# Channel ranges of a conv / k-means / EM kernel taken row block by row block, and three convolution steps of the second image placed inside the k-means loop

## What was changed

DVE takes the range of each row block of each tile as soon as ACT has raised `conv_done` for that step (two reductions of 128x512 into `lo_step` and `hi_step`), and `k_means` reduces the eight values of each tile. The two convolution steps ahead of the Gram loop are gone. In their place three steps (16, 17 and 18) are issued in pieces: PE's loop over the iterations is written out, and after the `kt` matmuls of iteration `it` come the taps from 27 it / 11 to 27 (it + 1) / 11 rounded down, that is 2, 2, 3, 2, 3, 2, 3, 2, 3, 2, 3 taps. Steps 16, 17 and 18 thus end in the iterations 3, 7 and 10 (counted from 0). Stage 1 leaves out step 18 too. ACT, POOL and SP have the same instructions as before.

```diff
--- before.py
+++ after.py
@@ -150,6 +150,8 @@
 
         lo = sb("lo", [P, TILES])
         hi = sb("hi", [P, TILES])
+        lo_step = sb("lo_step", [P, TILES, S])
+        hi_step = sb("hi_step", [P, TILES, S])
         xnorm = sb("xnorm", [P, 2, TILES, P])
         xnormT = sb("xnormT", [P, 2, TILES * P])
         gram = sb("gram", [P, TILES, TILES * P])
@@ -344,9 +346,11 @@
                         eng.tensor_scalar(taps[:, kt, n, :], sel, wd[:, kt, k:k + 1], None, ALU.mult)
             eng.drain().then_inc(taps_ready[t], 1)
 
-        def made_early(j, phase):
-
-            return isinstance(j, int) and j == 1 and phase == "start"
+        EARLY = 3
+
+        def made_early(j, t, u, h):
+
+            return isinstance(j, int) and j == 1 and t == 0 and 2 * u + h < EARLY
 
         def load(eng, b, t, s, h):
             eng.dma_start(xin[:, h, :, 1:XR + 1, :].rearrange("c i r w -> c i (r w)"),
@@ -631,24 +635,26 @@
             for free in free_from_start["tensor"]:
                 pe.sem_inc(free)
 
-            def conv_taps(j, t, u, h, phase, do_out):
+            def conv_taps(j, t, u, h, do_out, first=0, last=len(TAPS)):
 
                 g = STEPS * j + S * t + 2 * u + h
                 o = g - 2 * STEPS
-                pe.wait_ge(x_in[h], 8 * (STEPS * j + S * t) + 16 * u + 16)
-
-                pe.wait_ge(conv_taken, g + 2 if do_out else g + 1)
+                if first == 0:
+                    pe.wait_ge(x_in[h], 8 * (STEPS * j + S * t) + 16 * u + 16)
+                    pe.wait_ge(conv_taken, g + 2 if do_out else g + 1)
                 acc = conv_sum(do_out, h)
                 if isinstance(j, int) and j == 0:
                     pe.wait_ge(taps_ready[t], 1)
-                for n, (ky, kx) in enumerate(TAPS):
+                for n in range(first, last):
+                    ky, kx = TAPS[n]
                     if ky == 0 and TAPS[n - 1][0] != 0:
                         pe.wait_ge(halo, g + 1)
                     for i in range(2):
                         half = acc[G * i:G * (i + 1)]
                         mm = pe.matmul(half[:, :, 1:] if kx == 0 else half, taps[:, 2 * t + i, n, :],
                                        tap_input(h, i, ky, kx), start=n == 0, stop=n == len(TAPS) - 1)
-                mm.then_inc(conv_ps, 1)
+                if last == len(TAPS):
+                    mm.then_inc(conv_ps, 1)
 
             def means(bank, p, weights, blocks):
 
@@ -681,8 +687,6 @@
                     m.then_inc(km_g[h], 1)
 
                 ROUNDS = CHUNKS // 2
-                for h in range(2):
-                    conv_taps(1, 0, 0, h, "start", False)
                 turn(0, 0, first=True)
                 turn(0, 1, first=True)
                 gram_product(0, 0, first=True)
@@ -709,7 +713,15 @@
                 def all_ones(t):
                     return ones[:, :]
 
-                with pe.Fori(0, KM_ITERS + 1) as it:
+                def early_taps(it):
+                    done, goal = (len(TAPS) * EARLY * n // (KM_ITERS + 1) for n in (it, it + 1))
+                    while done < goal:
+                        step, first = divmod(done, len(TAPS))
+                        last = min(len(TAPS), first + goal - done)
+                        conv_taps(1, 0, step // 2, step % 2, False, first, last)
+                        done += last - first
+
+                for it in range(KM_ITERS + 1):
                     pe.wait_ge(km_dve, 2 * it + 1)
                     for a in range(TILES):
                         m = over_channels(PS_SMALL, K * a, lambda t: gram[:, t, a * P:(a + 1) * P], member)
@@ -717,6 +729,7 @@
                     over_channels(PS_T + 1, 0, all_ones, member).then_inc(km_pe, 1)
                     pe.wait_ge(km_dve, 2 * it + 2)
                     over_channels(PS_T, 0, all_ones, kt).then_inc(km_pe, 1)
+                    early_taps(it)
                 n = 2 * (KM_ITERS + 1)
                 pe.wait_ge(km_dve, n + 1)
                 over_channels(PS_SMALL, 0, all_ones, member).then_inc(km_pe, 1)
@@ -804,8 +817,8 @@
                                           start=q == 0, stop=q == GROUPS - 1)
                         m.then_inc(em_blk, 1)
 
-                    if do_conv and not made_early(j, phase):
-                        conv_taps(j, t, u, h, phase, do_out)
+                    if do_conv and not made_early(j, t, u, h):
+                        conv_taps(j, t, u, h, do_out)
                     if phase == "start":
                         if h == 0:
                             if not (isinstance(j, int) and j == 1):
@@ -892,9 +905,8 @@
             f_kc = feat[:, :, :].rearrange("p c k -> p k c")
 
             def k_means():
-                both = conv[:, 0, 0:TILES * PX].rearrange("c (t x) -> c t x", t=TILES)
-                dve.tensor_reduce(lo[:, :], both, AX.X, ALU.min)
-                red(hi[:, :], both, ALU.max)
+                dve.tensor_reduce(lo[:, :], lo_step[:, :, :], AX.X, ALU.min)
+                red(hi[:, :], hi_step[:, :, :], ALU.max)
                 tt(hi[:, :], hi[:, :], lo[:, :], ALU.subtract)
                 tsc(hi[:, :], hi[:, :], 1e-12, None, ALU.max)
                 recip(hi[:, :], hi[:, :])
@@ -1203,7 +1215,13 @@
 
                 runs(do_em, dve, round_, do_out)
 
-            dve.wait_ge(conv_done, STEPS)
+            for t in range(TILES):
+                for s in range(S):
+                    dve.wait_ge(conv_done, S * t + s + 1)
+                    rows = conv[:, 0, t * PX + CN * s:t * PX + CN * (s + 1)]
+                    dve.tensor_reduce(lo_step[:, t, s:s + 1], rows, AX.X, ALU.min)
+                    dve.tensor_reduce(hi_step[:, t, s:s + 1], rows, AX.X, ALU.max)
+            dve.drain()
             dve.wait_ge(pads_ready, 1)
             dve.wait_ge(setup_in, 16 * SETUP_DMAS)
             tsc(inv_std[:, :], bnp[:, 3, :], BN_EPS, None, ALU.add).then_inc(bn_var, 1)
```

## The computation

```python
x = conv_general_dilated(sx, w_down, window_strides=(2, 2), padding=((1, 1), (1, 1)), feature_group_count=c2)
xx = x[0].reshape(c, h * w)                                  # image 0 alone
mn, mx = xx.min(axis=1, keepdims=True), xx.max(axis=1, keepdims=True)
xs = (xx - mn) / jnp.maximum(mx - mn, 1e-12)
labels = _kmeans_labels(xs)                                  # K = 8, KM_ITERS = 10
...
wa = v5.reshape(b, K, h * w).transpose(0, 2, 1)              # cluster means of every image
mu, var = _gmm_fit(wa)                                       # N = 2, EM_ITERS = 10
...
up = jnp.repeat(gate[:, :, None, None] * x + x, 2, axis=1) * w_up[None, :, None, None]
return _bilinear_up_x2(up) + sx
# second layer
y = relu6((w_fuse @ relu6(w_guide @ mean(x)) - bn_mean) * inv_std * bn_gamma + bn_beta)
return x + y[:, :, None, None]
```

## Where the time went without the edit

| | us |
|---|---|
| median of 3 runs (2356.22 to 2361.98) | 2359.64 |
| the profiled execution | 2354.2 |
| its span, first to last instruction | 2352.4 |
| PE, DVE, ACT, POOL busy | 1974.8, 1345.7, 1276.0, 961.8 |

### Profiler output for the unedited kernel

One profiled execution on the slowest core, in us unless ns is written; L12 is line 12 of the kernel. 1 busy time (PEld: TensorE's weight loads), 2 busy tenths in 40 slices (PEclk: granted clock), 3 DMA queues, 4 the chain that ended last, 5 costly groups with the idle time before them and its releaser, 6 DMA issues.

```text
span 2352.4 us, 37758 instructions
## 1 busy us (share of the span) xinstructions
PE 1974.8 (84%) x12185; PEld 1163.7 (49%) x12185; DVE 1345.7 (57%) x3488; ACT 1276.0 (54%) x1582; POOL 961.8 (41%) x1240
## 2 busy tenths in 40 slices
PE   7997679998999989999998999989999898445653
PEld 2336633444555455445554455445554555344543
DVE  0035244257665776476646765576657765777754
ACT  5533024366666665666566656665666655333653
POOL 0000001145454454445544454454544545445872
PEclk9997579999999999998999999898999998555766
DMA  6641045379999999999999999999999999876999
GB/s 240 247 176 71 0 185 208 145 300 402 407 362 422 425 425 381 411 405 405 387 395 424 425 417 394 401 398 403 366 422 425 425 372 376 331 272 251 417 427 405
DMA packets 109872, 808.80 MB, mean 344 GB/s; under 512 B 10880, under 2 KB 10880, under 8 KB 11392
## 3 DMA queue, kind: packets, MB, share of 16 engines
q1 hardware_dynamic: 75424, 542.35, 55.8%
q10 hardware_dynamic: 34272, 264.25, 28.7%
HBM read 538.12 MB, written 268.44 MB: 343 GB/s over the span
## 4 chain that ended last, share of the span: by engine, by line
PE 61%; DVE 18%; DMA 12%; DVEq 4%; issue 3%; ACT 1%; ACTq 0%; SPq 0%
PE ps L649 34%; PE ps L839 8%; PE ps L660 6%; DVE xres L1195 5%; PE ps L789 4%; DMA xres<-x 4%; PE ps L800 3%; DMA out<-xres 3%; DVEq L1198 2%; DMA xin<-x 2%; DVE part L866 2%; DMA out<-xin 2%; PE ps L826 1%; PE ps L705 1%; DVE xin L1195 1%
## 5 line engine op out<-in xcount | busy, mean ns | idle before, releaser
L649 PE MATMUL ps<-xin,taps 128*64 128x512 f32 (+1 forms) x4608 | 1082.9, 623 | 18.2 <-DMA xin<-x 14.6
L1195 DVE SCALAR_TENSOR_TENSOR xres<-ps,scale,xres 128x512 f32<-128x512 f32 x928 | 634.0, 745 | 131.3 <-PE ps L839 66.6
L649 PEld LDWEIGHTS ps<-xin,taps 128*64 128x64 f32 x4608 | 335.9, 137 | 683.2 <-issue 676.3
L586 ACT ACTIVATE xres<-xres,shift 128x2048 f32<-128x2048 f32 x232 | 455.5, 1993 | 118.3 <-DMA xres<-x 115.3
L567 ACT ACTIVATE junk<-xin 128x2048 bf16<-128x2048 f32 x256 | 488.8, 1909 | 32.3 <-issue 21.2
L839 PE MATMUL ps<-cst,pairs 64*128 64x128 f32 x4096 | 367.4, 348 | 107.6 <-DVE xres L1195 68.2
L839 PEld LDWEIGHTS ps<-cst,pairs 64*128 64x128 f32 x4096 | 335.6, 252 | 120.8 <-issue 115.9
L558 ACT ACTIVATE pairs<-ps 128x512 f32<-128x512 f32 x256 | 144.0, 594 | 388.5 <-PE ps L789 383.1
L489 POOL TENSOR_TENSOR lines<-lines,above 128x64 f32<-128x64 f32 x128 | 41.0, 320 | 642.9 <-DVEq L1078 374.3
L490 POOL TENSOR_TENSOR lines<-lines,conv 128x1024 f32<-128x1024 f32 x128 | 303.5, 2371 | 0.0
L485 POOL TENSOR_TENSOR lines<-rise,cst 128x1152 f32<-128x1152 f32 x128 | 271.3, 2120 | 23.8 <-issue 13.2
(11 more groups left out here) (170 smaller groups left out, 1434.0 us busy)
## 6 DMA issues: line engine op xcount, KB each, us to landing
xin<-x ACTq DMA_DIRECT2D x126, 2048.0 KB, 12.8
xres<-x SPq DMA_DIRECT2D x232, 1024.0 KB, 14.1
out<-xres SPq DMA_DIRECT2D x232, 1024.0 KB, 9.7
xin<-x SPq DMA_DIRECT2D x24, 1024.0 KB, 14.4
out<-xin SPq DMA_DIRECT2D x24, 1024.0 KB, 15.5
xin<-x SPq DMA_DIRECT2D x2, 2048.0 KB, 12.1
cst<-consts SPq DMA_DIRECT2D x1, 420.0 KB, 3.2
wg<-w_guide SPq DMA_DIRECT2D x1, 256.0 KB, 12.6
```

Source lines behind the costliest of these rows:

```text
L586: act.activation(c, c, ACT.Identity, bias=shift[:, p, 2 * t + i:2 * t + i + 1]) \
L649: mm = pe.matmul(half[:, :, 1:] if kx == 0 else half, taps[:, 2 * t + i, n, :], tap_input(h, i, ky, kx), start=n == 0, stop=n == len(TAPS) ...
L1195: m = dve.scalar_tensor_tensor(dst, up, sc, dst, ALU.mult, ALU.add)
```

## Measured

New time over old: 0.9864, so faster.

The changed kernel takes 2326.26 us (median of 4 runs, 2323.14 to 2332.41) against 2358.98 us before (4 runs); the ratio is 0.9864, with a 95% interval of 0.9838 to 0.9891. Run again later, it had 0.989 (0.9863 to 0.9918). Over all 11 runs of this study the changed kernel has a median of 2329.2 us (2323.1 to 2338.1), and the kernel before 2359.1 us over 69 runs (2346.0 to 2368.0). The forecast was 2340.4 us with a range from 2327: right in direction, too small by a third or more, and the first median lies 0.7 us beyond the range.

A forecast was written before the change was run, and what follows sets the result against it. One chain passing from engine to engine, from image 0's last convolution step to stage 1's first EM iteration, was taken as the bound; 2354.2 - 15.5 - 3.3 - 0.4 = 2335.0 us profiled, median 2340.4, range 2327 to 2353.

The forecast's parts named there:

- Ranges: Between the last convolution step of image 0 and the first normalised block: 18.38 us become 2.9, gaining 15.5 us.
- The longer idle time: PE ahead of the Gram loop idles 4.4 us instead of 3.42; same half-clock start of the loop, so no cost.
- The iterations: Taps inside the 11 k-means iterations: between +14.5 us at half clock and -13.0 at full clock, taken as -2.0 us.
- six in ten at full clock: Share of the k-means iterations assumed at full clock, weighing +14.5 us by 0.4 and -13.0 us by 0.6.
- the rival: Full clock all through the k-means iterations: -31.6 us in all, 2328 us; chance 0.12.
- The 128 records and step 18: Behind the iterations, 8-column records start at full rate, -1.3 us; step 18 leaving stage 1 gains 0.4 us.
- The waits: In the iterations, step 18's first tap waits for its input load in iteration 7; costed at nothing.
- The part behind: Everything after the shortened chain is only brought forward; no change in its length.
- The rival that the gain is given back later: Middle images: one more of the long kind costs about 11 us, giving 2351 us; chance 0.08.

The follow-up runs named there:

- ranges_alone: The kernel before with only the ranges by row block; steps 16 and 17 stay ahead of the Gram loop, step 18 in stage 1; 2348.47 us, ratio 0.9942.
- hold_short: Changed kernel plus unread PE products: 4 before the Gram loop, 1 before the first iteration, 1 behind each two-tap piece, 4 before the first block sums; 2338.5 us.
- taps_alone: The changed kernel with the two long range reductions put back; 2352.96 us, ratio 0.9962.
- hold_km: hold_short without its 4 unread products ahead of the first block sums; 2334.84 us.
- hold_iter: Changed kernel plus unread 128x512 products behind each iteration's taps, three after two taps, one after three; 2333.31 us.
- hold_all: hold_iter plus unread products before the Gram loop (9), the first iteration (4) and block sums (8), and one per three pairs of the 128 records; 2353.5 us.

## Review

### Why the prediction was right or wrong

**Ranges: right.** Forecast 15.5 us, measured 15.1 (from the copy of step 15 to the first transpose 19.85 us before and 4.76 after). DVE after the change:

```profile
151.00 0.69 DVE L1222 TENSOR_REDUCE lo_step<-conv 128x1 f32<-128x512 f32 x1 [7.10 <-ACTq L600]
151.60 0.68 DVE L1223 TENSOR_REDUCE hi_step<-conv 128x1 f32<-128x512 f32 x1
152.44 0.17 DVE L884 TENSOR_SCALAR inv_std<-bnp 128x4 f32<-128x4 f32 x1 [0.16 <-issue]
152.72 0.17 DVE L908 TENSOR_REDUCE lo<-lo_step 128x2 f32<-128x16 f32 x1
...
153.71 0.17 DVE L884 TENSOR_SCALAR hi<-hi 128x2 f32<-128x2 f32 x1 [0.50 <-issue]
153.96 0.17 DVE L896 RECIPROCAL hi<-hi 128x2 f32<-128x2 f32 x1
154.20 1.11 DVE L919 TENSOR_SCALAR xnorm<-conv,lo,hi 128x128 f32<-128x128 f32 x4
```

3.2 us from the first reduction to the first block; I had 2.9. The 0.69 us of a reduction is the 0.686 of the earlier trace rows. A gap of 0.50 us that I did not have is more than the difference; the two reductions over eight values took less than I had. `ranges_alone` shows that the gain needs the other half of the change: with steps 16 and 17 where they were it is 2.8 us.

**The longer idle time: too small.** I took nothing; the Gram loop lost 1.0 us (33.13 to 34.12), since the clock was at 0.50 for 6 us in it instead of 3. `hold_short`, with PE kept busy there, has 31.50.

**The iterations: a term that was mis-sized.** Forecast -2.0 us between +14.5 and -13.0, measured -8.25 (71.41 to 63.16). The two levels were right: an iteration at full clock takes 5.19 us (5.24 forecast), and one in which PE is at half clock with two taps 7.12 (6.97 forecast). What failed is how I weighed them. PE in three iterations, at half clock, at full clock, and with both:

```profile
194.24 1.87 PE L709 MATMUL ps<-member,gram 128*128 128x8 f32 x8 [0.29 <-DVEq L880]
195.97 1.00 PE L709 MATMUL ps<-member,ones 128*128 128x8 f32 x4
196.82 1.00 PE L709 MATMUL ps<-kt,ones 128*128 128x8 f32 x4
197.75 3.68 PE L654 MATMUL ps<-xin,taps 128*64 128x512 f32 x8
201.36 1.34 PE L709 MATMUL ps<-member,gram 128*128 128x8 f32 x8
...
227.80 1.06 PE L709 MATMUL ps<-member,gram 128*128 128x8 f32 x8 [0.37 <-DVEq L880]
...
232.99 1.06 PE L709 MATMUL ps<-member,gram 128*128 128x8 f32 x8 [1.27 <-DVEq L880]
233.90 0.59 PE L709 MATMUL ps<-member,ones 128*128 128x8 f32 x4
234.35 0.60 PE L709 MATMUL ps<-kt,ones 128*128 128x8 f32 x4
234.88 4.31 PE L654 MATMUL ps<-xin,taps 128*64 128x504 f32 x12
239.13 1.24 PE L709 MATMUL ps<-member,gram 128*128 128x8 f32 x8
```

The first of them is at half clock throughout. The last falls to half clock only within its piece, after the 12 records on which DVE waits have run at full rate, and costs 6.14 us instead of the 8.66 that I charged for three taps at half clock (6.42 + 2.24). Only three of the eleven iterations take over 6 us. So I had counted iterations as being at one level or the other, when most of the half clock (20 us of the 63) fell on taps that the gap hides in part. The forecast of six in ten at full clock was near the 0.68 of the time that the granted clock has here; with 0.68 the weighing of the prediction gives -4.2 us, so that 4 of the 6 us by which the term was off lie in the price of half clock and 2 in its share. What the iterations gain differs from profile to profile: the same instructions took 61.4 to 69.0 us in the kernels that have them (62.4 to 63.2 in the changed one itself), presumably by where the drops fall. (The 3.38 and 5.07 us for a piece at half clock come out as 3.36 and 5.04 from the 0.42 us of a record, 0.3 us over all pieces.)

By the rule of the Trainium skill that stood beside the rival (the page "TensorE: Matmul & The Clock Gate", its section "Why this matters for your kernels"), the full clock would have held through the iterations. It did not: PE is never idle for more than 1.3 us in them, and the clock falls four times.

**The 128 records and step 18: right.** The records gained 0.84 us (1.3 forecast). From their end to step 20 it is 40.1 us before and 40.2 after: no effect, as forecast (-0.4). PE waits for `resp` and step 19 takes over the slow start, as the timeline has it beside the earlier trace rows:

```profile
303.13 1.89 PE L813 MATMUL ps<-resp,feat 128*128 128x16 f32 x8 [6.89 <-DVEq L1090]
305.82 0.64 PE L839 MATMUL ps<-part,ones 128*128 128x34 f32 x2 [0.81 <-DVEq L880]
306.39 10.56 PE L654 MATMUL ps<-xin,taps 128*64 128x512 f32 x36
```

**The waits: none.** Step 18's load is issued at 213.23, and PE waits for no input in the iterations.

**The part behind: the term put at nothing.** The sum of these terms is 15.1 - 1.0 + 8.25 + 0.84 - 0.1 = 23.1 us against 19.2; the profiled stage 0 was 1.4 us longer, which leaves the 21.7 of the trace. With 21.7 us the forecast would have been 2337.9 us, well inside its range. What carried the time beyond it is the rest of the 30.9 us of the pair, 9.2, behind the excite net. There the prediction said that whatever shortens the chain "brings forward all that follows", and so took no change for the length of this part. The three profiles of each kernel show it 4.9 us shorter after the change in the mean, and they just overlap. The medians of all runs differ by 29.9 us, the parts up to the excite net by 22.7 in the means, which would leave 7 us behind; `ranges_alone` and `taps_alone` also gained more in their medians (10.6 and 6.1 us) than in their first parts (2.0 and 1.8 us). So some 5 to 7 us there are probably real, and the rest of the first pair's 9.2 is scatter. The cause stays open. One thing goes with it: summed over the trace's records of the granted clock, PE spends 498 to 508 us of this part at half clock in the three profiles before, and 474 to 485 us in the three after, and over all 19 profiles more half clock there goes with a longer part (correlation 0.77). No run shows which of the two follows from the other.

The rival that the gain is given back later did not happen, but its picture was half right: the long images of the earlier trace rows are those in which PE's loop jumps back, with its 5 us stall.

### What to carry to other kernels

A reduction over a whole buffer at the end of a stage can be done block by block as the blocks arrive, but it pays only if nothing else holds the engine that comes next: 15 us here together with the moved steps, 3 without. Work put into the gaps of a latency-bound loop also sets the clock of the loop, and how much of it there is decides: 27 taps in pieces of two and three brought the iterations from 71 to 63 us, 18 taps in pieces of one and two to 74. (No run changed the length of the pieces alone.) When such a gain is priced, split each pass into the instructions that the chain waits for and those that the gap hides; half clock costs much on the first and little on the second.

### What the hardware showed that I had not expected

PE stops for 4.9 to 6.1 us each time its loop over pairs of images jumps back, in every kernel of this study, and two kernels with added code ahead of the loop have a second stop (4.1 to 5.3 us in `hold_short`, 2.1 and 2.4 in `hold_km`). A matmul of 128x512 in f32 with 128 columns of weights takes some 0.9 us at full clock (in `hold_iter` the next matmul starts 2.68 us after the first of six such records), about as long as two with 64 columns take in a step (36 records in 8.26 us, four of them 0.92 us). And a mean clock of 0.5 does not say that PE idles: the 128 records of 8 columns, back to back, ran wholly or for the most part at half clock in every kernel with no products among them (all 27.5 us before the change), and in `hold_all`, with a product to every 12 of them, the clock still fell after 14 us.
